# In layer 0 of a graph network TensorE picks two of each group's 25 columns of rows, and projects in four parts

### What is the reference?

```
h = relu(layernorm(x))                      # 12500 x 64
e_proj = edge_attr @ Wl + bl                # 400000 x 64
msg = relu(h[src] + e_proj)
agg = segment_sum(msg, dst, num_segments=12500)
x = x + (h + agg) @ Wn + bn
```

### What does the change do?

- Layer 0 gathers 22 or 23 columns of a group instead of 24 or 25. TensorE picks the last two from the table of relu rows, split into three bf16 pieces of 64 elements; both picks use one PSUM bank, so the second waits until VectorE has taken the first (`taken`). The pieces, masks and temporaries overwrite `h_nodes` and `x_nodes`, which are loaded again behind the layer.
- The projection has four parts (7, 6, 6, 6 columns) in one bank instead of two in two; between them stand the picks for the next group.
- ScalarE takes the relu of the next group's first part before it copies the sums out.
- Counting takes 2, 1, 2, 1 groups in turn over the first 80 groups instead of 2 over the first 60, and TensorE waits for all the masks of a group before it counts.
- Splitting the table and preparing the picks are done ahead of the first group.

The diff, cut to its core (the attention layers keep their work and wait on semaphores that are now shared):

```diff
-QHALF = QUADS // 2
+COUNTS = (2, 1, 2, 1)
+QHALF = (GROUPS - 1) // sum(COUNTS)
+PICKS_0 = 2
+FEW_0 = G - PICKS_0
+CUT_0 = 63
...
+RELU_PARTS = slices((7, 14, 14, 14, 14, 7, 14, 14))[::-1]
...
+    def relu_pieces(self, J):
+
+        n = PIECES * D
+        if J.stop <= CUT_0:
+            v = self.h_nodes[:, :, :].rearrange("p j c -> p (j c)").bitcast(BF16)
+        else:
+            v, J = self.x_nodes[:, :, :].rearrange("p j c -> p (j c)").bitcast(BF16), slice(J.start - CUT_0, J.stop - CUT_0)
+        return v[:, J.start * n:J.stop * n].rearrange("p (j s c) -> p j s c", s=PIECES, c=D)
...
-    SPLIT = ((0, 13), (13, G))
-    proj = m.psum[:, 0:13 * D]
+    pick_place = m.area(at + 500, GROUPS, PICKS)
+    src_all = ew_all.bitcast(I32)
+    SPLIT = ((0, 7), (7, 13), (13, 19), (19, G))
+    SPLITS = len(SPLIT)
+    proj = m.psum[:, 0:7 * D]
+    ps_rows = m.psum[:, 512:512 + RUN * D].rearrange("p (r c) -> p r c", r=RUN)
...
+    hots, lane, chosen = m.relu_picks()
+
+    READY = AHEAD * SPLITS
...
+            sp.wait_ge(ew_free, 1)
+            sp.dma_start(src_all, m.src.rearrange("(p f) -> p f", p=P)).then_inc(picks_in, 16)
...
-                pool.wait_ge(projected, 2 * (4 * i + q) + 2)
+                pool.wait_ge(projected, SPLITS * (4 * i + q + 1))
                 pool.sem_inc(m.turn, 1)
-                for t in range(tiles_of(q, last, G)):
+                for t in range(tiles_of(q, last, FEW_0)):
                     pool.indirect_dma_start(rows_g[q][:, t, :], None, m.relu_table,
...
+            def spread_lane(g):
+                pe.wait_ge(m.lane_ready, g + 1)
+                for c in range(PICKS_0):
+                    done = nc.tensor.matmul(ps_lane[:, c, :], lane[:, c, :], m.ident[:, :], start=True, stop=True)
+                done.then_inc(m.spread, 1)
+
+            def pick(g, c, first=0, end=RUNS):
+                if first == 0:
+                    pe.wait_ge(m.hot_ready, PICKS_0 * g + c + 1)
+                    pe.wait_ge(taken, PICKS_0 * g + c + 1)
+                for b in range(first, end):
+                    pieces = m.relu_pieces(slice(b * RUN, (b + 1) * RUN))
+                    for piece in range(PIECES):
+                        done = nc.tensor.matmul(ps_rows, hots[c][:, b, :], pieces[:, :, piece, :],
+                                                start=b == 0 and piece == 0, stop=b == RUNS - 1 and piece == PIECES - 1)
+                if end == RUNS:
+                    done.then_inc(m.picked, 1)
+
+            def project_part(q, g, i, part, last):
+
+                k = q % 2
+                lo, hi = SPLIT[part]
+                if part == 0:
+                    pe.wait_ge(attr_in[k], 16 * (2 * i + q // 2 + 1))
+                pe.wait_ge(relued, SPLITS * g + part + 1)
+                for t in range(lo, hi):
+                    nc.tensor.matmul(proj[:, (t - lo) * D:(t - lo + 1) * D], attr[k][:, t, :], m.w_edge[:, :],
+                                     start=t == lo, stop=False)
+                if part == 0:
+                    pe.wait_ge(gathered[q], 16 * tiles_before(q, i, last, FEW_0))
+                if part == SPLITS - 1:
+                    pe.wait_ge(combined, PICKS_0 * (g + 1))
+                    if alone(q) and not last:
+                        pe.wait_ge(rows_in, 16 * P * (i + 1))
+                nc.tensor.matmul(proj[:, 0:(hi - lo) * D], m.ident[:, :], rows_g[q][:, lo:hi, :].rearrange("p g c -> p (g c)"),
+                                 start=False, stop=True).then_inc(projected, 1)
+
             def project(q, g, i, last=False):
-
-                k = q % 2
-                pe.wait_ge(attr_in[k], 16 * (2 * i + q // 2 + 1))
-                for half, (lo, hi) in enumerate(SPLIT):
-                    pe.wait_ge(relued, 2 * g + half + 1)
-                    for t in range(lo, hi):
-                        nc.tensor.matmul(proj[:, (t - lo) * D:(t - lo + 1) * D], attr[k][:, t, :], m.w_edge[:, :],
-                                         start=(t - lo) % BANK == 0, stop=False)
-                    if half == 0:
-                        pe.wait_ge(gathered[q], 16 * tiles_before(q, i, last, G))
-                        if alone(q) and not last:
-                            pe.wait_ge(rows_in, 16 * P * (i + 1))
-                    for t in range(lo, hi, BANK):
-                        end = min(t + BANK, hi)
-                        last_one = nc.tensor.matmul(proj[:, (t - lo) * D:(end - lo) * D], m.ident[:, :],
-                                                    rows_g[q][:, t:end, :].rearrange("p g c -> p (g c)"),
-                                                    start=False, stop=True)
-                    last_one.then_inc(projected, 1)
+                project_part(q, g, i, 0, last)
+                if not last:
+                    pick(g + 1, 0, 0, RUNS // 2)
+                project_part(q, g, i, 1, last)
+                if not last:
+                    pick(g + 1, 0, RUNS // 2, RUNS)
+                project_part(q, g, i, 2, last)
+                if not last:
+                    spread_lane(g + 2)
+                    pick(g + 1, 1)
+                project_part(q, g, i, 3, last)
             def count_up(slot, nth, close=False):
             def first(q, g, i):
                 project(q, g, i)
-                for slot in range(2):
-                    count_up(slot, 2 * g + slot + 1)
+                pe.wait_ge(hot, sum(COUNTS) * i + sum(COUNTS[0:q + 1]))
+                for n in range(COUNTS[q]):
+                    nth = sum(COUNTS[0:q]) + n
+                    count_up(nth % 2, sum(COUNTS) * i + nth + 1)
             def between():
-                for nth in range(8 * QHALF + 1, GROUPS + 1):
+                for nth in range(sum(COUNTS) * QHALF + 1, GROUPS + 1):
                     count_up((nth - 1) % 2, nth, close=nth == GROUPS)
                 pe.wait_ge(totals_ready, 1)
                 nc.tensor.matmul(ps_before, m.before[0:HI, 0:HI], run_count[:, LO - 1:LO], start=True, stop=True).then_inc(before_ready, 1)
+            pe.wait_ge(m.split, len(RELU_PARTS))
+            spread_lane(0)
+            pick(0, 0)
+            spread_lane(1)
+            pick(0, 1)
             run_halves(pe, first, between, project)
         @blk.scalar
         def _(act):
+            def lay_out_keep(g):
+                act.wait_ge(scanned, g + 1)
+                nc.scalar.activation(keeps[:, :, 1:W], along(m.keep[:, bass.ds(g * G, G)], 1, D), ACT.Copy)
+
+            def relu_part(g, part):
+                lo, hi = SPLIT[part]
+                if part == 0:
+                    act.wait_ge(terms_free, g + 1)
+                act.wait_ge(projected, READY + SPLITS * g + part + 1)
+                nc.scalar.activation(terms[:, :, 1 + lo:1 + hi],
+                                     proj[:, 0:(hi - lo) * D].rearrange("p (g c) -> p c g", c=D), ACT.Relu).then_inc(relued, 1)
+
             def body(q, g, i, last=False):
                 k = q % 2
-                act.wait_ge(scanned, g + 1)
-                nc.scalar.activation(keeps[:, :, 1:W], along(m.keep[:, bass.ds(g * G, G)], 1, D), ACT.Copy)
-                act.wait_ge(terms_free, g + 1)
-                for half, (lo, hi) in enumerate(SPLIT):
-                    act.wait_ge(projected, READY + 2 * g + half + 1)
-                    nc.scalar.activation(terms[:, :, 1 + lo:1 + hi],
-                                         proj[:, 0:(hi - lo) * D].rearrange("p (g c) -> p c g", c=D), ACT.Relu).then_inc(relued, 1)
+                for part in range(1, SPLITS):
+                    relu_part(g, part)
+                if not last:
+                    relu_part(g + 1, 0)
                 act.wait_ge(scanned, g + 2)
                 act.wait_ge(stored[k], 16 * (2 * i + q // 2 + 1))
                 nc.scalar.activation(rows_out[k], sums[k][:, :, 1:W].rearrange("p c g -> p g c"), ACT.Copy).then_inc(rows_ready, 1)
                 act.wait_ge(rows_ready, g + 1)
                 act.dma_start(out_v[:, bass.ds(g * G, G), :], rows_out[k]).then_inc(stored[k], 16)
+                if not last:
+                    lay_out_keep(g + 1)
             def between():
...
-            act.dma_start(pick_src, m.src.rearrange("(p g t) -> p g t", p=P, t=G)[:, :, FEW:G]).then_inc(picks_in, 16)
+            for b, J in enumerate(RELU_PARTS):
+                rest = rests[b % 2][:, 0:width(J), :]
+                if b > 1:
+                    act.wait_ge(m.split, b - 1)
+                nc.scalar.activation(rest, m.h_nodes[:, J, :], ACT.Copy).then_inc(rest_ready, 1)
+                act.wait_ge(rest_ready, b + 1)
+                nc.scalar.activation(m.relu_pieces(J)[:, :, 0, :], rest, ACT.Copy).then_inc(m.first_piece, 1)
+                act.wait_ge(m.first_rest, b + 1)
+                nc.scalar.activation(m.relu_pieces(J)[:, :, 1, :], rest, ACT.Copy).then_inc(m.second_piece, 1)
             act.wait_ge(keep_ready, 1)
+            relu_part(0, 0)
+            lay_out_keep(0)
```

(171 more changed lines are left out.)

30 lines of the change are left out of this document (17 added, 13 removed).

### What did one profiled run look like?

How to read it: one execution, slowest core, us unless ns; L and a number is a source line. 1 busy time by engine, 2 the same in 40 slices (tenths; PEclk the granted TensorE clock), 3 DMA queues, 4 the chain that set the end, 5 groups by cost and what they waited for, 6 DMA issues and landing times. The chain is left out here.

```text
span 11623.7 us, 186352 instructions
## 1 busy us (share of the span) xinstructions
PE 8914.9 (77%) x44423; PEld 4972.2 (43%) x44423; DVE 6944.8 (60%) x7451; ACT 2550.1 (22%) x2471; POOL 8554.7 (74%) x8978
## 2 busy tenths in 40 slices
PE   3555556445454459999999999946999999999993
PEld 2434444333333334444444444423444444444441
DVE  5554555111111138777877877844778778778784
ACT  1222222222222112222222222211222222222221
POOL 6777777777777667777777777756777777777774
PEclk8666666555555559999999999976999999999996
DMA  5333333333333212222222222211222222222222
GB/s 140 81 81 78 81 81 79 83 78 81 81 78 84 54 39 69 66 69 69 69 69 66 69 69 69 69 50 36 69 69 69 69 66 69 69 69 69 66 69 64
DMA packets 567808, 828.12 MB, mean 71 GB/s; under 512 B 362345, under 2 KB 367052, under 8 KB 557930
## 3 DMA queue, kind: packets, MB, share of 16 engines
q0 software_dynamic: 287008, 311.19, 14.9%
q10 hardware_dynamic: 100796, 342.32, 7.7%
q1 hardware_dynamic: 179118, 167.17, 6.5%
HBM read 462.92 MB, written 361.81 MB: 71 GB/s over the span
## 5 line engine op out<-in xcount | busy, mean ns | idle before, releaser
L1484 POOL DMA_INDIRECT stream<-att_table,idx x4030 | 3815.4, 947 | 1229.7 <-issue 1229.7
L826 POOL DMA_INDIRECT work<-relu_table,idx x3094 | 2932.0, 948 | 952.0 <-issue 943.1
L871 PE MATMUL psum<-work,ident 128*128 128x512 f32 x1000 | 745.0, 900 | 1678.1 <-DMA work<-relu_table,idx 1389.0
L1006 DVE TENSOR_TENSOR_SCAN work<-work,psum 128x1664 f32<-128x1664 f32 x125 | 452.6, 3621 | 2603.6 <-ACT psum L906 2603.6
L1484 POOL DMA_INDIRECT work<-att_table,idx x1346 | 1274.8, 947 | 453.4 <-issue 410.0
L1502 PE MATMUL psum<-h_nodes,dst_hi 128*128 128x476 bf16 x6000 | 1309.8, 374 | 144.2 <-DVE dst_hi L1607 143.9
L1502 PE MATMUL psum<-h_nodes,dst_lo 128*128 128x476 bf16 x6000 | 1259.5, 364 | 0.0
L1502 PE MATMUL psum<-h_nodes,one_hot 128*128 128x476 bf16 x6000 | 1258.4, 364 | 0.0
L863 PE MATMUL psum<-w_edge,stream 65*128 65x64 f32 x6250 | 1075.3, 350 | 179.2 <-ACT psum L906 179.2
L863 PEld LDWEIGHTS psum<-w_edge,stream 65*128 65x128 f32 x6250 | 1035.8, 262 | 340.6 <-ACT psum L906 338.9
L871 PEld LDWEIGHTS psum<-work,ident 128*128 128x128 f32 x1000 | 295.7, 325 | 1954.3 <-DMA work<-relu_table,idx 1272.8
(11 more groups left out here) (270 smaller groups left out, 9540.1 us busy)
## 6 DMA issues: line engine op xcount, KB each, us to landing
edge_rows<-work ACTq DMA_DIRECT2D x250, 900.0 KB
stream<-att_table ACTq DMA_DIRECT2D x7936, 0.3 KB
work<-att_table SPq DMA_DIRECT2D x7936, 0.3 KB
stream<-in_edge_attr SPq DMA_DIRECT2D x125, 800.0 KB
edge_sums<-work ACTq DMA_DIRECT2D x125, 800.0 KB, 3.5
stream<-att_table,idx POOLq DMA_INDIRECT x4030
work<-relu_table SPq DMA_DIRECT2D x3968, 0.2 KB
work<-relu_table,idx POOLq DMA_INDIRECT x3094
```

The costliest lines, as they stand in the source:

```text
L826: pool.indirect_dma_start(rows_g[q][:, t, :], None, m.relu_table, bass.IndirectOffsetOnAxis(m.idx[:, q, t:t + 1], 0)).then_inc(gathered[q] ...
L871: last_one = nc.tensor.matmul(proj[:, (t - lo) * D:(end - lo) * D], m.ident[:, :], rows_g[q][:, t:end, :].rearrange("p g c -> p (g c)"), s ...
L1006: nc.vector.tensor_tensor_scan(sums[k].rearrange("p c g -> p (c g)"), keeps.rearrange("p c g -> p (c g)"), terms.rearrange("p c g -> p (c ...
L1484: pool.indirect_dma_start(rows_g[q][:, t, :], None, m.att_table, bass.IndirectOffsetOnAxis(m.idx[:, q, t:t + 1], 0)).then_inc(gathered[q], 16)
```

### What were the times without the change?

| | |
|---|---|
| Time, median of 3 runs | 11616.46 us (11612.68 to 11619.75) |
| Profiled execution: its own time, its span | 11625.47 us, 11623.7 us |
| Busy share of TensorE, VectorE, ScalarE, GpSimd | 77%, 60%, 22%, 74% |
| Granted TensorE clock, mean of the span | 0.821 |
| Granted clock, 300 to 1900 us; 2100 to 3900; 4400 to 7600 | 0.62; 0.54; 0.99 |
| Gathers of layer 0 (L826, 3094 of them) | 2932.0 us busy, 952.0 us idle before them, 943.1 of it issue |
| Matmuls that add 512-element spans of gathered rows (L871) | 1678.1 us idle before them, 1389.0 of it waiting for gathers |
| Gathers of the attention layers (L1484, 4030 and 1346) | 3815.4 and 1274.8 us busy |

### What happened to the run time?

Run time went up by 6.4%.

The changed kernel takes 12364.08 us (median of four executions, 12353.51 to 12365.82) beside 11618.1 us: 1.0641 times the time before, 95% interval 1.0624 to 1.0657. The profiled execution took 12363.32 us, its span is 12361.5 us.

The account below looks back on a forecast made before the run. TensorE's work in series with its wait for VectorE's late masks was to bound layer 0's first half: +880, -110, -115, +60 and +25 sum to +740 us on 11618.1, so 12,350 us, range 12,000 to 12,600.

Parts of the forecast that it names:

- A looped group: Layer 0, first half: 25 to 31 us of TensorE work plus 11 us, about 42 us with the clock falling.
- the wait for masks: Layer 0, first half: TensorE waits for VectorE's counting masks, made behind next_picks, adding 11 us a group.
- 80 looped groups, against 31 us each: Layer 0, first half: eighty groups that also count take 3360 instead of 2480 us, +880 us.
- The other 45 groups: Layer 0, groups without counting: they save 110 us, and four groups gathered ahead at the turn save about 115.
- Later start (table split, first picks): Start of layer 0: splitting the table and the first picks delay the first projection, +60 us.
- Counting between the halves, nodes loaded again: Layer 0, between its halves and behind it: this counting and reloading the nodes add +25 us.
- That gathers would no longer pace the loop: Layer 0: GpSimd's gathers, about 28.5 us a group, no longer pace; as pacer, 125 groups would save 310 us.
- The prediction's strongest other way: Layer 0: masks hidden, GpSimd still paces at 28.5 us a group, about 11,340 us; faster by over 0.2% had 0.08.
- That a looped group is TensorE's work plus the wait, in series: Layer 0, first half: 25 to 31 us of TensorE work plus 11 us of waiting, 38 us at full clock.
- The clock: Layer 0, first half: TensorE's clock falls back in the stall, taking a group from 38 to about 42 us.

### Why was the prediction right?

The prediction said 12,350 us, range 12,000 to 12,600, slower with a chance of 0.90; 12,364 us were measured. The main cause is the one that it named: in the groups that also count (the looped groups), VectorE makes the counting masks only behind its work on the next group's picks, which waits for TensorE's last pick, and TensorE then waits for those masks, 8.3 us for one pair and 14.3 us for two, before it can go on. With the masks moved ahead of the pick work, and nothing else changed, the kernel took 11,410 us, 1.8% less than before the change instead of 6.4% more: 955 us hang on the order of two calls.

Term by term, from the times of TensorE's instructions in layer 0:

| Term | Predicted | Measured |
|---|---|---|
| A looped group | 42 us | 40.9 us (141.3 to 3416.6 us for 80) |
| of it, the wait for masks | 11 us | 11.3 us (8.26 and 14.26 in turn) |
| 80 looped groups, against 31 us each | +880 us | +795 us |
| The other 45 groups | -225 us | -180 us (1215 us instead of 1395) |
| Later start (table split, first picks) | +60 us | +64 us (first projection at 141.3 us; 125 groups of 31 us that ended at 3952 us began at 77) |
| Counting between the halves, nodes loaded again | +25 us | +58 us (47 us from 3416.6 to 3463.7, and 11 us behind the layer) |
| Sum | +740 us | +738 us (spans) |

The instructions of TensorE at which the 80 looped groups begin and end, and the first one of the other 45 groups (start us, length us):

```profile
141.29 1.67 PE L922 MATMUL psum<-w_edge,stream 65*128 65x64 f32 x14
...
3413.68 2.87 PE L950 MATMUL psum<-one_hot 128*98 128x128 bf16 x25 [8.25 <-DVE one_hot L1172]
...
3463.67 3.23 PE L922 MATMUL psum<-w_edge,stream 65*128 65x64 f32 x14
```

- That gathers would no longer pace the loop: right. GpSimd's gathers waited at least 677 us for projections between 400 and 3600 us, where before, between 400 and 1640 us, they had waited for nothing but issue. The prediction's strongest other way, that the masks are hidden and the gathers still pace at 28.5 us a group (11,340 us), did not come about, but the kernel with the masks moved ahead shows what it would have been: 29.0 us a group, gathers and their issue filling 97% of GpSimd's time from 400 to 3300 us, and 11,410 us.
- That a looped group is TensorE's work plus the wait, in series: right. When only a third of the pick matmuls were done, the waits kept their 8.25 and 14.25 us and the group shrank to 35.8 us (not to some 30, mostly since the granted clock fell from 0.82 to 0.67). When the counting was spread as one group over each of 120 groups, each of them waited 8.25 us and the kernel took 12,693 us.
- The clock: the prediction allowed 4 us a group for it (38 to 42 us). Work at full clock is 26.8 us (27.5 us with two counted and 26.1 with one, from groups at full clock in the kernel with the masks moved ahead), the wait 11.3, and so 2.9 us are the clock. Filling the waits with unused matmuls raised the granted clock from 0.82 to 0.98 and took 112 us off, 1.4 us for each of the 80 groups, net of some 1.1 us that a gap of the filled kernel's own and the slow matmuls behind it cost. The Trainium skill, page "TensorE: Matmul & The Clock Gate", section "Part 1: The HAM clock gate", says that the slow clock is the default and that activity lifts it. These runs agree: the granted clock was 0.82 with the waits and 0.98 with them filled.
- What was off: the other 45 groups were put at the gather's 28.5 us with four gathered in advance, 1170 us; they are paced by TensorE, busy 97% of that stretch, at 27.0 us, with a granted clock of 0.93; TensorE waited for gathers for 10.7 us in all. And the counting between the halves costs 47 us in full, since no projection runs meanwhile and TensorE, no longer the gathers, sets the pace. The other 45 groups saved 45 us less than said and the counting and reloading cost 33 us more, while the looped groups, mostly by an overrated clock, cost 85 us less than said. These errors cancel; that the sum is within 2 us of the measured one is luck.
- Of the reloading: behind the layer, VectorE waits 17.3 us for x_nodes, which the picks' data had overwritten and which is loaded again:

```profile
4715.82 6.69 DVE L1499 TENSOR_TENSOR x_nodes<-x_nodes,rows 128x6272 f32<-128x6272 f32 x1 [17.31 <-DMA x_nodes<-in_x]
```

  Other work goes on beside that wait: the kernel's end comes only 11 us later after the last projection than before (738 less 727).

What was not tried: the four-part projection and the earlier relu without picks. In the kernel with the masks moved ahead they are in place and a group takes 29.0 us with TensorE busy for 95%, so they cannot be the cause of the 41 us; what they are worth by themselves stays open.

### What carries over to other kernels?

When work is added on one engine and its results are handled on another, look at where in the second engine's order that handling stands: if it waits for the end of the first engine's work, all that stands behind it becomes a wait of the first engine, in series with its work. Put what depends on nothing ahead of what waits; here the order of two steps decided between 6.4% slower and 1.8% faster. Price such a chain by adding the durations from one engine's release to the other's, not by comparing busy times: VectorE was busy for only half of the looped groups' time.

### What did the runs show of the hardware?

- TensorE's idle time costs more than itself. Mean granted clock from 300 to 1900 us: 0.62 before, 0.82 with the change, 0.81 with an 8.25 us wait in each group, 0.98 with the wait filled, and 0.67 when the picks were cut to a third. Cutting 56 pick matmuls, some 10.6 us at full speed, from a group saved only 5.2 us.
- The slow work behind a wait does not grow with the idle time ahead of it, and it differs behind equal waits. Behind a wait of 8.26 us (at 1036.63 us in the changed kernel) the matmuls ran at half speed (1.2 GHz) for some 11 us, while behind one of 14.26 us the 14 projection matmuls already took 1.73 us, full speed, after 50 counting matmuls; behind another of 14.25 us the counting took 5.57 us instead of 4.37, and behind another of 8.25 us (at 1119.93) the 14 took 1.98 us, not the 3.19 us of 1039.30. TensorE's timeline of the changed kernel:

```profile
1082.64 4.37 PE L950 MATMUL psum<-one_hot 128*98 128x128 bf16 x50 [14.26 <-DVE one_hot L1172]
1086.85 1.73 PE L922 MATMUL psum<-w_edge,stream 65*128 65x64 f32 x14
...
1089.22 4.14 PE L909 MATMUL psum<-h_nodes,x_nodes 128*128 128x448 bf16 x21
...
1161.93 5.57 PE L950 MATMUL psum<-one_hot 128*98 128x128 bf16 x50 [14.25 <-DVE one_hot L1172]
```

- With the waits filled, TensorE had a gap of 2.5 to 3.7 us without any releaser but issue once in each turn of its loop (four groups, 18 gaps between 400 and 3200 us). The other kernels have none, not even the one with the masks moved ahead, which has no long wait that could hide it; its cause stays open.
